# Every fourth row tile of a graph layer transposed by TensorE instead of by DMA, with v and y in one PSUM bank

**Profile.** How to read it: one execution, slowest core, us unless ns; L and a number is a source line. 1 busy time by engine, 2 the same in 40 slices (tenths; PEclk the granted TensorE clock), 3 DMA queues, 4 the chain that set the end, 5 groups by cost and what they waited for, 6 DMA issues and landing times.

```text
span 356.5 us, 6633 instructions
## 1 busy us (share of the span) xinstructions
PE 296.1 (83%) x2268; PEld 219.7 (62%) x2268; DVE 240.6 (67%) x497; ACT 183.5 (51%) x213; POOL 67.5 (19%) x90
## 2 busy tenths in 40 slices
PE   0158697797888779799979999999999999999574
PEld 0056576686777668696446776665666556676453
DVE  2799467778888888745357765567665687667631
ACT  1999757687888784223643334432244422444400
POOL 1036543324434343112000000000000000000000
PEclk9987989899999998999999999999999999999888
DMA  7999999999999999930387989888788888794670
GB/s 273 370 290 239 226 233 199 264 256 244 235 240 244 245 246 240 240 64 0 120 215 163 210 204 232 209 198 189 194 218 221 216 154 211 202 237 95 125 145 16
DMA packets 143551, 72.41 MB, mean 203 GB/s; under 512 B 134320, under 2 KB 139312, under 8 KB 139568
## 3 DMA queue, kind: packets, MB, share of 16 engines
q1 hardware_dynamic: 143536, 72.23, 86.0%
HBM read 36.57 MB, written 2.10 MB: 108 GB/s over the span
## 4 chain that ended last, share of the span: by engine, by line
issue 55%; PE 21%; DMA 11%; SPq 10%; ACT 2%; POOL 1%; DVE 0%; POOLq 0%; DVEq 0%
PE ps_o L380 17%; SPq L246 8%; DMA t_hi<-row_hi 5%; DMA t_lo<-row_lo 4%; DMA adj_s<-in_adj 2%; PE ps_s L422 2%; SPq L252 1%; PE ps_s L415 1%; PE ps_t L415 1%; POOL rstd L316 1%; SPq L228 1%; ACT mask L513 1%; ACT mask L510 1%; ACT row_hi L520 1%; PE ps_t L392 0%
## 5 line engine op out<-in xcount | busy, mean ns | idle before, releaser
L380 PE MATMUL ps_o<-x_split,t_hi 128*128 128x256 f16 x512 | 92.1, 285 | 24.7 <-issue 14.6
L380 PE MATMUL ps_o<-v_split,t_hi 128*128 128x256 f16 x512 | 87.8, 278 | 6.9 <-DMA t_lo<-row_lo 6.9
L380 PE MATMUL ps_o<-x_split,t_lo 128*128 128x256 f16 x256 | 72.8, 284 | 0.0
L380 PEld LDWEIGHTS ps_o<-x_split,t_hi 128*128 128x128 f16 x512 | 50.7, 102 | 34.7 <-issue 27.4
L380 PE MATMUL ps_o<-v_split,t_lo 128*128 128x256 f16 x256 | 71.3, 279 | 0.0
L316 POOL TENSOR_TENSOR rstd<-var_eps,minus_half 128x1 f32<-128x1 f32 x32 | 17.6, 550 | 238.1 <-DVE var_eps L666 238.0
L380 PEld LDWEIGHTS ps_o<-v_split,t_hi 128*128 128x128 f16 x512 | 50.8, 100 | 17.6 <-issue 9.9
L653 DVE TENSOR_TENSOR row_lo<-inc,row_hi 128x2048 f16<-128x2048 f32 x24 | 55.8, 2325 | 0.4 <-ACT row_hi L520 0.4
L461 PE MATMUL ps_s<-xt_hi,yt_hi 128*128 128x512 f16 x128 | 48.6, 380 | 4.6 <-DVE chunk_max L771 4.6
L461 PE MATMUL ps_s<-xt_lo,yt_hi 128*128 128x512 f16 x128 | 48.5, 379 | 0.0
L461 PE MATMUL ps_s<-xt_hi,yt_lo 128*128 128x512 f16 x128 | 48.5, 379 | 0.0
(11 more groups left out here) (101 smaller groups left out, 344.6 us busy)
## 6 DMA issues: line engine op xcount, KB each, us to landing
adj_s<-in_adj SPq DMA_DIRECT2D x31, 1024.0 KB, 6.2
xs<-in_x SPq DMA_DIRECT2D x4, 512.0 KB, 9.7
out<-out_t SPq DMA_DIRECT2D x16, 128.0 KB, 2.8
adj_s<-in_adj SPq DMA_DIRECT2D x2, 512.0 KB, 4.6
t_hi<-row_hi SPq DMA_TRANSPOSE x32, 4.7
t_lo<-row_lo SPq DMA_TRANSPOSE x32, 4.4
wq_s<-in_wq SPq DMA_DIRECT2D x1, 256.0 KB, 6.5
wk_s<-in_wk SPq DMA_DIRECT2D x1, 256.0 KB, 6.5
```

The lines of the kernel that those rows point to most:

```text
L380: last = nc.tensor.matmul(ps_o[b][:, 0:D], left[:, j, :], right[:, j, c:c + D], start=(j == 0 and a == 0), stop=(j == NT - 1 and a == 2))
```

**Starting point.**

- median of 3 runs: 357.73 us (357.15 to 360.25)
- profiled execution: 358.35 us, span 356.5 us
- PE busy: 296.1 us (83%)
- DVE busy: 240.6 us (67%)
- ACT busy: 183.5 us (51%)
- POOL busy: 67.5 us (19%)
- PE busy from 100 to 120 us: 16.82 us of 20
- PE busy from 200 to 260 us: 58.57 us of 60
- waits of PE's layer 1 product (L380) for t_lo's DMA, 20 to 165 us: 10.1 us in 6 waits
- layer 1 products: 27.4 to 163.5 us

**Task.**

```python
# layer 1
mask = adj > 0
head = mask / max(sqrt(sum(mask * mask, -1)), 1e-12)
inc = adj + head
x1 = layernorm(x + (inc @ x) / sum(inc, -1))
# layer 2
q, k, v = x1 @ Wq.T + bq, x1 @ Wk.T + bk, x1 @ Wv.T + bv
attn = softmax(q @ k.T / sqrt(256) + adj + adj)
out = layernorm(x1 + attn @ v)
```

**Change tried.** In layer 1 the row tiles 0, 4, 8 and 12 are no longer turned by DMA. PE transposes their fp32 inc in 16 pieces of 128 x 128 into the four score banks, in the step before, after the third group of the running product; ACT casts each bank to t_hi and DVE subtracts to get t_lo, bank by bank, straight into the buffers that the product reads. So that all four score banks are free, v and y now share one bank, in all steps (before, v alternated between two banks), and the column c goes, by matmuls of its own, beside the x1 transposes in the other bank. The x1 transposes therefore wait for ACT's reading of v and c of the row before, and the v/y product waits for v_lo and y of the row before. ACT waits for v and y together. DVE's v_lo moves ahead in its step. The steps are unrolled by four instead of two, and bq_wide moves from DVE to POOL.

```diff
+        ps_v, ps_y = ps_t[1][:, 0:D], ps_t[1][:, D:2 * D]
...
+        def ps_c(t):
+            return (ps_o[t % 2] if isinstance(t, int) and t >= NT - 2 else ps_t[0])[:, D:D + 2]
+        def on_pe(k):
+            return k % RING == 0
...
             for n in range(NT):
-                turn_hi(n)
-                turn_lo(n)
+                if not on_pe(n):
+                    turn_hi(n)
+                    turn_lo(n)
...
 # PE, x1_transpose
                     pe.wait_ge(xt_lo_done, t)
+                    pe.wait_ge(v_hi_done, NT - 2 if isinstance(t, int) and t == NT - 1 else t)
...
 # PE, v_y_product
+                    pe.wait_ge(y_kept, t * KD)
+                    pe.wait_ge(v_lo_done, t)
...
-                        last = nc.tensor.matmul(v[:, 0:D + 2], left[k], right[:, k, :],
-                                                start=(k == 0 and a == 0), stop=(k == KD - 1 and a == 2))
-                last.then_inc(v_done, 1)
+                        ends = dict(start=(k == 0 and a == 0), stop=(k == KD - 1 and a == 2))
+                        nc.tensor.matmul(ps_v, left[k], right[:, k, 0:D], **ends)
+                        last = nc.tensor.matmul(ps_c(t), left[k], right[:, k, D:D + 2], **ends)
...
+            def inc_transposes(p):
+                pe.wait_ge(inc_done, p + 1)
+                if not isinstance(p, int) or p > 0:
+                    pe.wait_ge(lo_part_done, p)
+                for g in range(NG):
+                    for i in range(LANES):
+                        c = (g * LANES + i) * P
+                        last = nc.tensor.transpose(ps_s[g][:, i * P:(i + 1) * P], inc[0][:, c:c + P], ident[:, :])
+                    last.then_inc(trans_done, 1)
...
                 for g in range(NG):
                     product_group(1 - b, g, x_split)
                     if g == 1 and vy:
-                        v_y_product(s - 3, 1 - b)
+                        v_y_product(s - 3)
+                    if g == 2 and trans and on_pe(k + 1):
+                        inc_transposes(s + 1)
...
 # ACT
+            def inc_hi_groups(p):
+                if not isinstance(p, int) or p > 0:
+                    act.wait_ge(prod_done, p - 1)
+                for g in range(NG):
+                    act.wait_ge(trans_done, p + g + 1)
+                    nc.scalar.copy(t_hi[0][:, g * LANES:(g + 1) * LANES, :], ps_s[g][:, :]).then_inc(hi_part_done, 1)
...
+                if groups and on_pe(k):
+                    inc_hi_groups(s)
+                if hi and not on_pe(k + 1):
+                    inc_hi_tile(s + 1, k + 1)
                 if ahead:
-                    mask_tile(s + 3, 1 - b)
+                    mask_tile(s + 3, 1 - k % 2)
                 if vy:
-                    v_y_tile(s - 3, 1 - b)
+                    v_y_tile(s - 3)
                 if xt:
                     xt_hi_tile(s - 2)
...
 # DVE
+            def inc_lo_groups(p):
+                for g in range(NG):
+                    gs = slice(g * LANES, (g + 1) * LANES)
+                    dve.wait_ge(hi_part_done, p + g + 1)
+                    nc.vector.tensor_tensor(t_lo[0][:, gs, :], ps_s[g][:, :].rearrange("p (a n) -> p a n", a=LANES),
+                                            t_hi[0][:, gs, :], ALU.subtract).then_inc(lo_part_done, 1)
...
                 if ahead:
-                    inc_tile(s + 1, 1 - b)
+                    inc_tile(s + 1, k + 1)
+                if v:
+                    v_lo_tile(s - 4)
                 if xt:
                     xt_lo_tile(s - 3)
-                if lo:
-                    row_lo_tile(s, b, inc[b][:, :])
+                if lo and on_pe(k):
+                    inc_lo_groups(s)
+                elif lo:
+                    inc_lo_tile(s, k)
                 if norm:
                     edge(s - 2, b)
-                if v:
-                    v_lo_tile(s - 4, b)
-                if norm:
                     x1_tile(s - 2, b)
```

More of the change, by code:

```diff
@@ L149, in gnn_layers @@
         inc_done = sem("inc_done")
+        trans_done = sem("trans_done")
+        hi_part_done = sem("hi_part_done")
+        lo_part_done = sem("lo_part_done")
         row_hi_done = sem("row_hi_done")
@@ L165, in gnn_layers @@
         xt_lo_done = sem("xt_lo_done")
-        v_done = sem("v_done")
         v_hi_done = sem("v_hi_done")
@@ L190, in dma_count, with turned1, turned2 @@
             return (n + 2 - b) * 8
[L192 to L202, removed]
+        def ps_c(t):
+            return (ps_o[t % 2] if isinstance(t, int) and t >= NT - 2 else ps_t[0])[:, D:D + 2]
+        def on_pe(k):
+            return k % RING == 0
+        def turned1(m, b):
+            return (m + 1) * 8 if b else (m + 2) * 4
+        def turned2(t, b):
+            return NT * 8 + (t + 1) * 8 if b else NT * 4 + (t + 2) * 8
         def wait_apart(eng, settled, *awaited):
@@ L330, in layer1_step @@
                     head_norm(s + 3, 1 - b)
-            for n in range(3):
-                head_norm(n, n % 2)
+            head_norm(0, 0)
+            head_norm(1, 1)
+            pool.wait_ge(w_loaded, 16 * 4)
+            for k in range(KD):
+                nc.gpsimd.tensor_scalar(bq_wide[:, k, :], ones[:, :], bq_s[:, k:k + 1], None,
+                                        ALU.mult).then_inc(bq_wide_done, 1)
+            head_norm(2, 0)
             pool.wait_ge(wv_loaded, 16 * 2)
@@ L394, in x1_transpose, with v_y_product @@
                 last.then_inc(xt_done, 1)
-            def v_y_product(t, b):
+            def v_y_product(t):
                 pe.wait_ge(xt_lo_done, t + 1)
+                if isinstance(t, int) and t >= NT - 2:
+                    pe.wait_ge(z_done, t + 1)
                 if isinstance(t, int) and t == 0:
@@ L401, in v_y_product @@
                     pe.wait_ge(w_bias_done, 2 + KD)
[L402 to L405, removed]
                 else:
                     pe.wait_ge(y_kept, t * KD)
-                    if not isinstance(t, int) or t >= 2:
-                        pe.wait_ge(v_lo_done, t - 1)
-                v, y = v_bank(t, b), y_bank(t)
+                    pe.wait_ge(v_lo_done, t)
                 xh = [xt_hi[:, k, bass.ts(t, P)] for k in range(KD)]
@@ L421, in v_y_product, with layer1_step @@
                         for a, (left, right) in enumerate(((g_hi, xh), (g_hi, xl), (g_lo, xh))):
-                            last = nc.tensor.matmul(y[:, gs], left[:, k, gs], right[k],
+                            last = nc.tensor.matmul(ps_y[:, gs], left[:, k, gs], right[k],
                                                     start=(k == 0 and a == 0), stop=(k == KD - 1 and a == 2))
                 last.then_inc(y_done, 1)
-            def layer1_step(s, b, vy=True, xt=True):
-                pe.wait_ge(turned_hi[1 - b], turned_count(s - 1, 1 - b))
-                pe.wait_ge(turned_lo[1 - b], turned_count(s - 1, 1 - b))
+            def inc_transposes(p):
[7 more added lines that the diff above has]
+                    last.then_inc(trans_done, 1)
+            def layer1_step(s, k, vy=True, xt=True, trans=True):
+                b = k % 2
+                if on_pe(k - 1):
+                    pe.wait_ge(lo_part_done, s - 1 + NG)
+                else:
+                    pe.wait_ge(turned_hi[1 - b], turned1(s - 1, 1 - b))
+                    pe.wait_ge(turned_lo[1 - b], turned1(s - 1, 1 - b))
                 if not isinstance(s, int) or s >= 3:
@@ L439, in _ @@
             pe.wait_ge(ident_ready, 1)
+            inc_transposes(0)
             weight_product()
@@ L444, in _ @@
             layer1_step(1, 1, vy=False, xt=False)
[L445 to L449, removed]
+            layer1_step(2, 2, vy=False)
+            layer1_step(3, 3)
+            with pe.Fori(RING, NT - RING - 1, RING) as s:
+                for k in range(RING):
+                    layer1_step(s + k, k)
+            for k in range(RING):
+                layer1_step(NT - RING + k, k, trans=False)
             layer1_step(NT, 0)
@@ L466, in prob_product @@
                 pe.wait_ge(z_done, t + (NT - 1))
-                pe.wait_ge(turned_hi[b], turned_count(t + NT, b))
-                pe.wait_ge(turned_lo[b], turned_count(t + NT, b))
+                pe.wait_ge(turned_hi[b], turned2(t, b))
+                pe.wait_ge(turned_lo[b], turned2(t, b))
                 for g in range(NG):
@@ L477, in layer2_step @@
                 prob_product(t - 2, b)
+            pe.wait_ge(lo_part_done, NT)
             qk_chunk(0, 0, 0, first=True)
@@ L481, in _ @@
             x1_transpose(NT - 1, 1)
-            v_y_product(NT - 2, 0)
-            pe.wait_ge(y_kept, (NT - 2) * KD)
-            pe.wait_ge(v_lo_done, NT - 2)
+            v_y_product(NT - 2)
             qk_chunk(0, 0, 2, first=True)
@@ L487, in _ @@
             qk_chunk(0, 0, 3, first=True)
-            v_y_product(NT - 1, 1)
+            v_y_product(NT - 1)
             for c in range(NG):
@@ L514, in mask_tile, with inc_hi_tile @@
```

(118 more changed lines are left out.)

**Effect.** The edit cost 0.96% of the run time.

The changed kernel takes 361.46 us (median of 20 runs, 357.13 to 363.83) against 357.45 us before (20 runs): the ratio is 1.0096, with a 95% interval of 1.0069 to 1.0123. It is slower by 1%, where 353.7 us was forecast. The profiled execution has a span of 359.7 us against 356.5 us. First the busy times on the page of the changed kernel, its slices of DMA, two of its costliest groups and a line of its DMA issues (28 transposes where there were 32).

The account below looks back on a forecast made before the run. The prediction took a loop through the DMA queue, the mask and xt_hi, not one full engine, to hold layer 1's steps. From 357.7 us it took 1 (start) and 4 (early steps), added 1 (end): 353.7 us, range 346 to 361.

Parts of the forecast that it names:

- The start: Layer 1, rows 0 and 1: row 0's product begins near 24 instead of 27.4 us; row 1 keeps about 1 us.
- The slow early steps: Layer 1 up to about 70 us: fewer queued transposes bring steps from nearly 10 towards 8.6 us, about 4 us more gained.
- The middle: Middle of layer 1: no gain, PE becomes tied to ACT; four steps near 34.5 us, as before.
- the step with PE's transposes: Layer 1, step before a PE row: PE has 2 us more, a step near 9.2 us.
- the PE row's own: Layer 1, step of a PE row: ACT has 2.5 us more ahead of it, a step near 9.9 us.
- The extra price of casting from PSUM: Layer 1, each PE row: casting in four pieces costs ACT and DVE an estimated 0.5 us each.
- The end: End of layer 1: the single v/y bank costs about 1 us; layer 2 is unchanged.
- The rival that was named: Layer 1: PE's tie to ACT lengthens eleven steps by 0.5 us or more, 362 us; slower by over 1% given 0.21.
- The sum: Whole kernel: 357.7 - 1 - 4 + 1 = 353.7 us.

Follow-up runs that it names:

- The banks alone: Kernel before with v and y in one bank, c beside the x1 transposes, v_lo earlier and the waits belonging to this, all rows by DMA: 361.07 us, ratio 1.0065.

**Why the prediction was wrong.**

**The outcome and its main cause.** The change was forecast to bring 357.7 us down to 353.7 us, and it made the kernel 1.0% slower (361.46 against 357.45 us). The DMA engines were relieved, and the kernel could not use it. The queue sends its DMAs in program order, and the load of the adjacency tile four rows on stood behind the two transposes of the present row. In the row behind a PE row these transposes were not ready, so the queue stood still (18.4 us in three waits for row_hi, and then for the product and for row_lo) with the next load behind them. ACT's mask waited for that load, ACT therefore read v and c late, and through the new tie the x1 transposes on PE waited for ACT (9.9 us in six waits). With only the loads moved ahead of the transposes, the changed kernel measured a ratio of 0.9943 (0.9907 to 0.9979) instead of 1.0096 (1.0069 to 1.0123). That is 1.5% of the 2.1% between the forecast and the measurement. Another 0.65% was measured for the room that the change makes for PE's transposes: v and y in one bank, the c matmuls and the tie, with all rows by DMA, gave 1.0065 (1.0021 to 1.0109), where the forecast had 1 us (0.3%) at the end. The move of the loads is no gain by itself: in the kernel without PE rows, whose DMA engines are full (a share of 1.07 from 80 to 100 us), it gave 1.0107.

**The start (forecast: about 1 us).** That row 0's product could start near 24 us was right (23.81 us; before, its first matmul started at 26.99 us and not at 27.4 us). That row 1 would keep 1 us of it was wrong: its product starts at 35.55 us, before at 35.53 us. Its row_lo stands behind a later mask on ACT (it starts at 28.65 us, before at 26.71 us), and t_lo went out at 31.16 us against 31.03 us.

**The slow early steps (forecast: 4 us more).** This is the step of the forecast that failed. It said that the steps up to 70 us, nearly 10 us each, would come down because fewer transposes were in the queue; it took a full DMA queue for the limit and its relief for time. The relief is in the trace: from 20 to 40 us the DMA share was 1.07 before and 0.82 after. But t_lo of rows 1, 2 and 3 went out at 31.16, 39.81 and 49.79 us, before at 31.03, 39.73 and 49.58 us. The place of row 0's transposes was spent with the queue waiting 6.0 us for row_lo of row 1, and between rows 1 and 3 nothing had been taken out of the queue. Row 4's place was spent waiting for row 5. Of the 5 us forecast for the start and these steps, 2.1 us were gained by 70 us, and behind the later PE rows, for which the forecast had no loss, more than that was lost.

**The middle (forecast: no gain and no loss, four steps near 34.5 us).** The terms on PE and ACT were nearly right. With the loads ahead of the transposes, four steps take just 34.5 and 34.2 us (71.19 to 105.7 to 139.91 us), the first four being 7.8, 10.4, 9.2 and 7.1 us: the step with PE's transposes, forecast at 9.2 us, took 10.4, the PE row's own, forecast at 9.9 us, took 9.2. The extra price of casting from PSUM, forecast at 0.5 us each, was 0.15 us on ACT and 0.2 us on DVE. In the changed kernel four steps took 36.6 and 34.6 us. Eight steps from row 3 to row 11 took 71.2 us against 68.3 us before: 0.36 us more in each. That the late loads make this difference is read from the waits (the masks of rows 9 and 10 waited 1.96 and 3.03 us for their loads) and from the kernel with the loads moved, which had fewer of them.

**The end (forecast: 1 us).** From row 11 to row 15 the changed kernel took 29.7 us against 26.2 us, 3.5 us more, and 0.7 us more to the first exp of layer 2. The 0.7 us are the single bank: v and y in one bank with all rows by DMA gives the same 6.94 us instead of 6.22. Of the 3.5 us, 1.5 us are clock: PE waited 2.67 us for t_lo of row 14 and then needed 4.14 us for half a product, for which it needs 2.62 us at full clock. With the loads moved ahead there was no such stretch, and the same four rows took 27.0 us.

**The rival that was named (the tie of PE to ACT lengthens every step by 0.5 us or more, 362 us).** It met the time, in part by luck. Its own sum does not give it: 0.5 us in eleven steps on top of 353.7 us is 359.2 us, and 362 us takes 0.75 us a step. The tie alone, added to the kernel before, measured a ratio of 0.9996 (0.9957 to 1.0035): PE then waited 14.8 us for ACT and 13.1 us less for t_lo. Taking the tie and the c matmuls out of the changed kernel brought it from 1.0096 to 1.0010, and out of the kernel with early loads only from 0.9943 to 0.9924. This fits a tie that costs only where ACT is late for another reason, and the order in the queue makes ACT late (the waits for c fell from 9.9 to 4.6 us when the loads were moved). It is not shown by the times: 0.9% and 0.2% are not clear of each other in these intervals, and the c matmuls went out with the tie.

**The sum.** -2.1 us early, +2.85 us in the middle, +3.5 us at the end, +0.7 us between the layers: 4.95 us at the first exp, where the forecast had -4 us. The span shows 3.2 us, because in the profiled execution of the kernel before the last product happened to run partly at a lower granted clock (0.66 from 345 to 350 us), and in that of the changed kernel at 1.00. The medians of 20 runs differ by 4.0 us.

**What stays open.** The banks alone cost 0.2 to 1.1%, of which 0.7 us between the layers and 0.16 us of c matmuls in a step are seen; the rest was not taken apart. The tie and the c matmuls were never taken out of the changed kernel one by one. How much of the gain from moving the loads is earlier data and how much is a clock that did not fall was not separated. A place for c away from the x1 transposes, and the old order of the masks at the start, were not tried.

**What to carry to other kernels.**

When work is taken off a queue that works in program order, look at what is next in it: a load whose buffer is free gains nothing while it stands behind transposes that are waiting for their data. Relief of a full resource is worth time only if the issue order lets the next transfer go earlier; check when its last condition was met against when it was sent (here near 59 us against 69.13 us; with the loads moved ahead it went near 53 us). A new wait can be free as long as a later wait in the same step hides it (14.8 us of waits moved the time by 0.4% at most), and it may start to cost when a change removes the one that hid it; so time a change and its enabling parts apart, and each part by itself.

**What the runs showed of the hardware.**

Sixteen fp32 transposes of 128 x 128 on PE took 1.91 us, 0.12 us each, though a single one is shown with 273 ns; one line of the timeline of the changed kernel has all sixteen:

```profile
50.41 1.91 PE L444 MATMUL ps_s<-ident,inc 128*128 128x128 f32 x16
```

The Trainium skill, "TensorE: Matmul & The Clock Gate", Part 4 (PE-mode transpose), has about 275 ns for one bf16 transpose within a kernel; the duration in this trace agrees, here for fp32, but in a row they are pipelined like matmuls, and the distance is what counts. Taking them out of PSUM cost 2.05 us on ACT (four casts) and 2.48 us on DVE (four subtractions), against 1.9 and 2.3 us for the row in SBUF.

The DMAs of one queue were seen to be sent in its program order: the load of row 9 went at 69.13 us, behind a t_lo sent at 67.11 us, though nothing else held it after about 59 us. The Trainium skill, "DMA: Bandwidth & Descriptors", section "Queues, rings and completion order", says that each DMA engine consumes a ring's descriptors in ring order. No row here shows the rings; what fits it is that in the kernel before, with the load moved ahead of the transposes, t_hi of row 1 held the queue for 7.51 us instead of 5.40 us and its t_lo went out 2.5 us later.

The granted clock is read from a view of the changed kernel by stretches (columns: stretch, length, busy us and instructions of PE, PEld, DVE, ACT, POOL, then granted clock, DMA share, GB/s). These are a wait of PE for t_lo and the half product behind it:

```profile
149.70:152.30 2.60, 0.00 (x0) 0.01 (x1) 2.20 (x2) 0.37 (x1) 0.00 (x0) 1.00 0.97 205
152.30:156.40 4.10, 4.08 (x24) 3.07 (x25) 2.00 (x6) 0.00 (x0) 1.28 (x2) 0.63 1.18 210
```

The clock shows 1.00 while PE is idle and 0.63 while it works again; the first matmuls are still 0.11 us apart, those from 153.30 us on 0.21 us. The Trainium skill, "TensorE: Matmul & The Clock Gate", Part 1, names two states of this clock, 1.2 and 2.4 GHz, and the two distances agree; so 0.63 is read as mostly the lower one with some of the higher. A wait of PE thus costs more than its own length at times: here 1.5 us on top of 2.67 us. The length of the wait alone does not decide it. In the kernel before the same came behind waits of 3.90, 3.03 and 2.00 us, and not behind one of 1.93 us; in the changed kernel it came behind one of 1.98 us, and not behind those of 2.15 and 2.01 us.
